# A Mamba block with routed experts: diagonals of B over 32 tokens, and drive matmuls on 64 rows each

**Profile.** One profiled execution on the slowest core, in us unless ns is written; L12 is line 12 of the kernel. 1 busy time (PEld: TensorE's weight loads), 2 busy tenths in 40 slices (PEclk: granted clock), 3 DMA queues, 4 the chain that ended last, 5 costly groups with the idle time before them and its releaser, 6 DMA issues.

```text
span 1097.8 us, 20576 instructions
## 1 busy us (share of the span) xinstructions
PE 767.0 (70%) x6820; PEld 676.2 (62%) x6820; DVE 987.9 (90%) x1509; ACT 614.9 (56%) x813; POOL 682.1 (62%) x287
## 2 busy tenths in 40 slices
PE   3467667766767686868677767676766632699995
PEld 1256566566657575756666666655756631699995
DVE  2499999999999999999999999999999976488885
ACT  4778586757675666557755766576634301233331
POOL 1057666665875577569755966696669453257665
PEclk9679789987988888889886988898788875799998
DMA  2400220051114111311231134103301535444441
GB/s 64 155 20 2 94 85 21 3 154 63 42 60 134 60 48 59 143 43 48 72 130 43 60 74 137 48 36 96 134 8 51 170 104 176 127 131 139 129 139 63
DMA packets 79564, 92.36 MB, mean 84 GB/s; under 512 B 8144, under 2 KB 64800, under 8 KB 79520
## 3 DMA queue, kind: packets, MB, share of 16 engines
q1 hardware_dynamic: 73120, 74.44, 22.5%
q0 software_dynamic: 6400, 17.34, 4.2%
HBM read 66.79 MB, written 20.77 MB: 80 GB/s over the span
## 4 chain that ended last, share of the span: by engine, by line
DVE 64%; issue 14%; PE 9%; DMA 3%; SPq 3%; ACT 2%; DVEq 2%; POOL 2%; POOLq 0%; ACTq 0%
DVE h L1055 45%; DVE diag L885 5%; PE drive L1399 2%; PE y L1412 2%; DVE stat L874 2%; DVE h L972 1%; DVE e_dt L898 1%; PE y L1338 1%; POOL sorted_d L535 1%; DMA h<-mod_rows_d 1%; DMA decay<-sorted_d 1%; DVE du_parts L914 1%; DVEq L1127 1%; DVE dt L903 1%; DVE zs L944 1%
## 5 line engine op out<-in xcount | busy, mean ns | idle before, releaser
L587 POOL TENSOR_TENSOR h<-h,c_rep 128x2048 f32<-128x2048 f32 x125 | 510.3, 4083 | 303.2 <-DVE h L1055 82.6
L1055 DVE TENSOR_TENSOR_SCAN h<-decay,drive 128x512 f32<-128x512 f32 x512 | 580.6, 1198 | 11.0 <-PE drive L1318 8.1
L648 ACT ACTIVATE decay<-dt,a_neg 128x1024 f32<-128x1024 bf16 x256 | 279.1, 1144 | 83.1 <-DVE h L1055 83.0
L1318 PE MATMUL drive<-diag,duT 128*128 128x128 bf16 x2048 | 173.8, 237 | 203.0 <-DVE h L1055 201.1
L1338 PE MATMUL y<-ident_f,h 128*128 128x128 f32 x2048 | 306.8, 315 | 1.1 <-DVE h L1061 0.8
L1338 PEld LDWEIGHTS y<-ident_f,h 128*128 128x128 f32 x2048 | 285.2, 167 | 12.1 <-issue 5.7
L1318 PEld LDWEIGHTS drive<-diag,duT 128*128 128x128 bf16 x2048 | 136.8, 107 | 241.7 <-DVE h L1055 216.4
L609 POOL DMA_INDIRECT out<-h2T,ids x72 | 90.0, 1250 | 65.6 <-DVE h2T L1155 48.8
L535 POOL DMA_INDIRECT sorted_d<-h,slot_i x64 | 72.3, 1130 | 39.7 <-DMA h<-mod_rows_d 17.0
L835 ACT ACTIVATE u<-drive 128x512 f32<-128x512 f32 x72 | 43.0, 597 | 85.0 <-PE drive L1399 84.4
L885 DVE TENSOR_TENSOR diag<-ident_pair,bT 128x2048 bf16<-128x2048 bf16 x64 | 76.0, 1211 | 1.8 <-ACT bT L742 1.8
(11 more groups left out here) (149 smaller groups left out, 820.9 us busy)
## 6 DMA issues: line engine op xcount, KB each, us to landing
c_rep<-c_rows_d SPq DMA_DIRECT2D x64, 512.0 KB, 5.6
decay<-sorted_d SPq DMA_DIRECT2D x72, 128.0 KB
decay<-sorted_d SPq DMA_DIRECT2D x72, 64.5 KB
x_sb<-x_in SPq DMA_DIRECT2D x9, 512.0 KB, 3.6
x<-x_in SPq DMA_DIRECT2D x8, 512.0 KB, 5.2
h<-x SPq DMA_DIRECT2D x8, 512.0 KB, 3.9
h<-mod_rows_d SPq DMA_DIRECT2D x16, 256.0 KB, 11.5
diag<-w_fc_in SPq DMA_DIRECT2D x8, 256.0 KB, 6.3
```

Source lines behind the costliest of these rows:

```text
L587: pool.tensor_tensor(hk, hk, c_rep[:, pair, :, :], ALU.mult).then_inc(s_hc, 1)
L648: last = act.activation(decay[:, DECAY_SLOT[k], s, :], dt[:, half, :], ACT.Exp, scale=a_neg[:, half, 2 * pair + s:2 * pair + s + 1])
L1055: last = dve.tensor_tensor_scan(h[:, k % H_RING, s, t0], decay[:, DECAY_SLOT[k], s, t0], pairs[:, :, s], 0.0, ALU.mult, ALU.add)
L1318: last = pe.matmul(drive[:, b, n * 2 * BLK:(n + 1) * 2 * BLK], duT[:, half, b * BLK_B + n, :], diag[:, pair, b * BLK_B + n, :], start=True ...
```

**Starting point.**

| what | value |
|---|---|
| median of three executions | 1101.32 us |
| the profiled execution, its own time | 1099.98 us |
| its span in the profile | 1097.8 us |
| VectorE (DVE) busy | 987.9 us, 90% |
| TensorE (PE) busy, 6820 matmuls | 767.0 us, 70% |
| TensorE weight loads (PEld) busy | 676.2 us, 62% |
| GpSimd (POOL) busy | 682.1 us, 62% |
| ScalarE (ACT) busy | 614.9 us, 56% |
| granted TensorE clock, mean | 0.852 |

**Computes.**

```python
# x: 16 sequences x 512 tokens x 128; D_INNER 256, D_STATE 16, 8 experts
mod = (silu(c) @ wmod) ...                       # sa, ca, ga, sb, cb, gb
h = layernorm(x) * (1 + ca) + sa
# selective state-space block
x_in, z = split(h.bf16 @ in_proj_w.T)
u = silu(causal_conv(x_in))
proj = u @ x_proj_w.T                            # dt_raw, B, C
delta = softplus(dt_raw @ dt_proj_w.T + dt_proj_b)
for t in tokens:                                 # per channel and state
    state = exp(delta_t * A) * state + (delta_t * u_t) * B_t
    y_t = sum(state * C_t over states)
out = ((y + u * D_skip) * silu(z)) @ out_proj_w.T
x = x + ga * out
h = layernorm(x) * (1 + cb) + sb
# each token through the expert of its largest router logit
x = x + gb * (square(relu(h @ fc[e])) @ proj[e])
```

**Patch.** A diagonal spans 32 tokens instead of 64. The 128 rows of a block now hold two groups of 64: in the lower 64 rows the high part and the rest of 32 tokens of the sequence's first 256, in the upper 64 those of 32 tokens of its last 256. A drive unit is made by 16 matmuls of 64 rows and 64 columns, alternately from the lower and the upper rows; the lower write the unit's first PSUM bank, the upper its second. `diag` has half the elements, and du is written by two products, one for each sequence, in the new order of tokens. The transposes of B come in parts of 32 rows. The weights of the experts, which lie over `diag` in the last turn, have their own name now; four experts are loaded ahead of the last turn's steps, the rest after every second step.

```diff
--- before.py
+++ after.py
@@ -40,9 +40,11 @@
 CHUNKS = BATCH // CH_B
 CT = CH_B * SEQ
 TT = CT // P
-BLK = 64
-NBLK = CT // BLK
-BLK_B = SEQ // BLK
+BLK = 32
+ROWS = P // 2
+BANK_T = SEQ // 2
+BLK_B = BANK_T // BLK
+NBLK = CH_B * BLK_B
 HALVES = DI // P
 PAIRS = STATES // 2
 STEPS = HALVES * PAIRS
@@ -176,16 +178,18 @@
         u = sb("u", [P, 2, HALVES, CT], BF16)
         zs = sb("zs", [P, 2, HALVES, CT], BF16)
         proj = sb("proj", [P, CT], BF16)
+
         bT = sb("bT", [P, NBLK, STATES], BF16)
         v_dt = sb("v_dt", [P, HALVES, CT], BF16)
         e_dt = sb("e_dt", [P, CT], F32)
         l_dt = sb("l_dt", [P, CT], F32)
 
         dt = sb("dt", [P, HALVES, CT], BF16)
-        du_parts = sb("du_parts", [P, NBLK, 2, BLK], BF16)
+        du_parts = sb("du_parts", [P, NBLK, 2, 2, BLK], BF16)
         duT = sb("duT", [P, HALVES, NBLK, P], BF16)
 
-        diag = sb("diag", [P, PAIRS, NBLK, BLK * 2], BF16)
+        late_w = sb("late_w", [P, EXPERTS * 2 * HID], F32)
+        diag = late_w[:, 0:PAIRS * NBLK * BLK].bitcast(BF16).rearrange("p (a k c) -> p a k c", a=PAIRS, k=NBLK)
         c_rep = sb("c_rep", [P, PAIRS, 2, CT], BF16)
         decay = sb("decay", [P, 3, 2, CT], F32)
         h = sb("h", [P, H_RING, 2, CT], F32)
@@ -237,10 +241,9 @@
         pad_i = sb("pad_i", [P, EXPERTS], I32)
         ids = sb("ids", [P, 2, RING], I32)
 
-        assert PAIRS == EXPERTS and NBLK * BLK == 2 * HID
-        weights = diag[:, :, :, :].rearrange("p a b c -> p (a b c)").bitcast(F32).rearrange(
-            "p (e w) -> p e w", e=EXPERTS)
-        flat_weights = weights.rearrange("p e w -> p (e w)")
+        assert PAIRS == EXPERTS and 2 * NBLK * BLK == 2 * HID
+        weights = late_w[:, :].rearrange("p (e w) -> p e w", e=EXPERTS)
+        flat_weights = late_w[:, :]
         tile_w = c_rep[:, :, :, :].rearrange("p a b c -> p (a b c)").bitcast(F32).rearrange(
             "p (n w) -> p n w", w=2 * HID)
 
@@ -374,7 +377,7 @@
             return {"xT": s_hT, "proj": s_proj, "bT": s_bT}[kind], 2 * j + n[0] + 1
 
         block = ctx.enter_context(nc.Block())
-        N_WEIGHTS, N_CONST, LINKS = 10, 19, 15
+        N_WEIGHTS, N_CONST, LINKS = 10, 21, 15
 
 
         @block.sync
@@ -407,6 +410,11 @@
                              c_rows_d[2 * pair:2 * pair + 2, :].rearrange("s t -> (s t)").partition_broadcast(P)
                              ).then_inc(s_c[pair], 16)
 
+            def load_weights(e):
+
+                sp.dma_start(weights[:, e, 0:HID], w_fc[:, e, :]).then_inc(s_wts, 16)
+                sp.dma_start(weights[:, e, HID:2 * HID], w_projT[:, e, :]).then_inc(s_wts, 16)
+
             sp.wait_ge(s_hT, 2)
             sp.dma_start(x_sb[:, :, :], x_v[1]).then_inc(s_x, 16)
             store_c_rows(0)
@@ -440,14 +448,17 @@
                                          [P, TT // CH_B, D])).then_inc(s_gaterow, 16)
                 if prepare:
                     sp.wait_ge(s_crows, 16 * (i + 2))
+                if scan and not prepare:
+
+                    for e in range(EXPERTS // 2, EXPERTS):
+                        load_weights(e)
                 for pair in range(PAIRS):
                     if prepare:
                         sp.wait_ge(s_hc, i * STEPS + PAIRS + pair + 1)
                         spread_c(i + 1, pair)
-                    elif scan:
+                    elif scan and pair % 2:
                         sp.wait_ge(s_drive, 2 * (i * STEPS + PAIRS + pair + 1))
-                        sp.dma_start(weights[:, pair, 0:HID], w_fc[:, pair, :]).then_inc(s_wts, 16)
-                        sp.dma_start(weights[:, pair, HID:2 * HID], w_projT[:, pair, :]).then_inc(s_wts, 16)
+                        load_weights(pair // 2)
             turns(sp, turn)
 
             sp.wait_ge(s_x, 16 * (CHUNKS + 1))
@@ -525,9 +536,10 @@
 
             pool.affine_select(out=earlier[:, :], in_=ones_b[:, :], compare_op=ALU.is_gt, fill=0.0, base=0,
                                pattern=[[1, P]], channel_multiplier=-1).then_inc(s_const, 1)
-            pool.wait_ge(s_const, 16)
-            pool.affine_select(out=ident_pair[:, :, :], in_=ident_pair[:, :, :], compare_op=ALU.not_equal, fill=1.0,
-                               base=-BLK, pattern=[[-1, BLK], [0, 2]], channel_multiplier=1).then_inc(s_const, 1)
+            for n in range(1, P // BLK):
+                pool.wait_ge(s_const, 15 + n)
+                pool.affine_select(out=ident_pair[:, :, :], in_=ident_pair[:, :, :], compare_op=ALU.not_equal, fill=1.0,
+                                   base=-n * BLK, pattern=[[-1, BLK], [0, 2]], channel_multiplier=1).then_inc(s_const, 1)
             pool.tensor_copy(ident_b[:, :], ident_f[:, :]).then_inc(s_const, 1)
             pool.memset(same_run[:, :, 0:1], 0.0).then_inc(s_const, 1)
             def scatter(t):
@@ -685,7 +697,7 @@
                 if not known(n, 1):
                     act.wait_ge(s_duT, 2 * n)
                 act.wait_ge(s_du, n + 1)
-                act.copy(du_parts[:, :, 0, :], du[:, :].rearrange("p (k t) -> p k t", t=BLK)).then_inc(s_high, 1)
+                act.copy(du_parts[:, :, :, 0, :], du[:, :].rearrange("p (k q t) -> p k q t", q=2, t=BLK)).then_inc(s_high, 1)
 
             def copy_duT(j, half, banks):
 
@@ -906,13 +918,19 @@
             def product(j, half):
 
                 dve.wait_ge(s_dt, 2 * j + half + 1)
-                dve.tensor_tensor(du[:, :], dt[:, half, :], u[:, parity(j), half, :], ALU.mult).then_inc(s_du, 1)
+                for b in range(CH_B):
+                    t0 = slice(b * SEQ, (b + 1) * SEQ)
+                    last = dve.tensor_tensor(du[:, t0].rearrange("p (n q t) -> p q n t", n=BLK_B, q=2),
+                                             dt[:, half, t0].rearrange("p (q n t) -> p q n t", q=2, n=BLK_B),
+                                             u[:, parity(j), half, t0].rearrange("p (q n t) -> p q n t", q=2, n=BLK_B),
+                                             ALU.mult)
+                last.then_inc(s_du, 1)
 
             def low_part(j, half):
 
                 dve.wait_ge(s_high, 2 * j + half + 1)
-                dve.tensor_tensor(du_parts[:, :, 1, :], du[:, :].rearrange("p (k t) -> p k t", t=BLK),
-                                  du_parts[:, :, 0, :], ALU.subtract).then_inc(s_low, 1)
+                dve.tensor_tensor(du_parts[:, :, :, 1, :], du[:, :].rearrange("p (k q t) -> p k q t", q=2, t=BLK),
+                                  du_parts[:, :, :, 0, :], ALU.subtract).then_inc(s_low, 1)
 
             def early_part(j, k):
                 if k == 8.5:
@@ -1234,10 +1252,13 @@
                         dst = claim(banks, f"bT{b}", i, j, i - 1)
                         pe.wait_ge(s_proj, 2 * j + b + 1)
                         for n in range(BLK_B):
-                            for up in range(2):
-                                last = pe.matmul(dst[up * BLK:(up + 1) * BLK, n * STATES:(n + 1) * STATES],
-                                                 proj[0:STATES, (b * BLK_B + n) * BLK:(b * BLK_B + n + 1) * BLK],
-                                                 ident_b[0:STATES, 0:STATES], start=True, stop=True)
+                            for part in range(P // BLK):
+
+                                wide = 2 * BLK if n == 0 and part == 0 else BLK
+                                t0 = b * SEQ + part // 2 * BANK_T + n * BLK
+                                last = pe.matmul(dst[part * BLK:part * BLK + wide, n * STATES:(n + 1) * STATES],
+                                                 proj[0:STATES, t0:t0 + wide], ident_b[0:STATES, 0:STATES],
+                                                 start=True, stop=True)
                         done(last, f"bT{b}")
                 if k in (11, 14):
                     half = int(k == 14)
@@ -1257,7 +1278,8 @@
                     pe.wait_ge(s_low, 2 * j + half + 1)
                     for n in range(BLK_B):
                         last = pe.transpose(dst[:, n * P:(n + 1) * P],
-                                            du_parts[:, b * BLK_B + n, :, :].rearrange("p a t -> p (a t)"), ident_b[:, :])
+                                            du_parts[:, b * BLK_B + n, :, :, :].rearrange("p q a t -> p (q a t)"),
+                                            ident_b[:, :])
                     last.then_inc(s_full[banks.bank(name)], 1)
 
             def finish_part(i, f, k, banks):
@@ -1314,10 +1336,12 @@
                     unit = 2 * (i * STEPS + k) + b
                     if not known(unit, 2):
                         pe.wait_ge(s_scan, unit - 1)
+
                     for n in range(BLK_B):
-                        last = pe.matmul(drive[:, b, n * 2 * BLK:(n + 1) * 2 * BLK],
-                                         duT[:, half, b * BLK_B + n, :], diag[:, pair, b * BLK_B + n, :],
-                                         start=True, stop=True)
+                        for q in range(2):
+                            rows, at = slice(q * ROWS, (q + 1) * ROWS), 2 * (q * BANK_T + n * BLK)
```

(2 more changed lines are left out.)

**Forecast.** VectorE was taken to bound the chunk turns. From 1101.3 us, less 32.6 for diagonals, plus 2.7 for du, 3 for new waits and 2 for the first chunk, came 1076.4 us; predicted 1076, range 1065 to 1098.

**Effect.** Run time went down by 2.7%.

The changed kernel takes 1071.70 us (median of four, 1070.26 to 1072.59); the kernel before, beside it, 1101.57 us (1100.98 to 1102.14). The ratio is 0.9728, with a 95% interval of 0.9711 to 0.9744. The profiled span falls from 1097.8 to 1068.5 us.

What follows compares the result with a forecast made beforehand.

Steps and rivals of the forecast that it cites:

- What bounds the turns: Seven chunk turns: VectorE sets the time, its scans idle only 2.9 us between 160 and 880 us, if TensorE stays ahead.
- The price of half a product: VectorE's diagonal products: 1,024 elements take about 700 ns instead of 1,210, about 170 ns fixed; 64 save 32.6 us.
- du in two products: VectorE: each of 16 du products becomes two of 512 elements, 0.17 us more each, together 2.7 us added.
- New waits for TensorE: Drive units of 16 small matmuls, 0.5 to 1.1 us, overrun the waits in fullest steps and at low clock: 3 us added.
- The place with room: TensorE's 201.1 us of waits for scans before its drive matmuls: the 16-matmul units mostly fit in there.
- The first chunk: First chunk's diagonals are not wholly on the path, so 2 us of the saving is taken back.
- The way to the other side: Drive matmuls: row groups don't overlap, small cost as full, 154 to 270 us extra; about 1126 us; chance of slower 0.13.

**Why the prediction was right.**

Forecast were 1076 us (1065 to 1098) and faster; measured were 1071.7 us, a ratio of 0.9728 (0.9711 to 0.9744).

**Main cause.** Through the turns of the chunks VectorE has next to nothing to wait for (busy for 98% of the time from first to last scan), and the change halves its diagonal products: 64 of them fall from 1.21 to 0.675 us, 34.2 us in all, with 1.1 us more for du. VectorE's busy time from first to last scan fell by 29.5 us, and that stretch by 28.5 us. In a test on the kernel before, the products of seven of the eight chunks left out half of their blocks and TensorE's work stayed as it was. That brought it from 1099.57 to 1071.51 us, and its turns (799.3 us from first to last scan) to those of the changed kernel (799.6; before 828.1). Making 62 of the diagonal products a second time in the changed kernel cost 35.2 us.

**What bounds the turns.** Said was: VectorE. That held, and held after the change: its scans sat idle for 10.4 us in the whole kernel, 11.0 before.

**The price of half a product.** Said was 0.70 us, from a fixed part of about 170 ns; that part and half of the rest give 0.69 us, and measured were 0.675, so the 64 gave 34.2 us and not 32.6. The fixed part was taken from products with f32 output (1,211 ns for 1,024 elements, with 16-bit inputs, and 692 ns for 512, all f32), and it was mis-sized. The two sizes of the diagonals, whose inputs and output are all 16-bit, now give 1,024 elements in 1,211 - 675 = 536 ns, 0.52 ns each, and leave 139 ns fixed. The products of du, with 16-bit inputs and f32 output, take (1,212 - 681) / 512 = 1.04 ns each, so 16-bit inputs alone did not halve the slope. The Trainium skill, "VectorE: DVE Perf Modes" (Side-by-side), has a two-operand product of 16-bit tensors at two elements a cycle beside about 150 cycles of start; the halved slope agrees. By that page a product of 1,024 would be (512 + 150) / 0.96 = 690 ns, an estimate; the trace has 675, and that decides.

**du in two products.** Said was 2.7 us more; VectorE's busy time for du grew by 1.1 us (19.4 to 20.5). The term took the full length of two products, at 0.69 us each. They took 0.681 us, and a product begins before the one ahead of it has ended in the trace (32 x 0.681 = 21.8 us of lengths fill 20.5 us), so the term was 1.6 us too large.

**New waits for TensorE.** Said was 3 us. From first to last scan VectorE's waits for TensorE grew from 8.1 to 9.2 us: those before scans stayed at 8.1 us, and 1.1 us came new in four waits for the output projection. At 1.9 us this was the largest miss of the sum. A drive unit, the matmuls for one sequence in one step, was put at 0.5 to 1.1 us, though the 21 ns of a small matmul cited beside it give 0.34 us for 16. It took 0.41 us at a granted clock of 1.00 and 0.61 us at 0.50. The small cost can't be put down to the row groups alone. With the same 16 narrow matmuls on all 128 rows a unit took 0.64 us at full clock, and the kernel 1068.17 us beside the changed kernel's 1069.7, no more than with row groups. The place with room was TensorE's wait for the scans (201 us), and it swallows 0.2 us a unit either way.

**The first chunk.** Said was that its diagonals are not wholly on the path, 2 us less gain. 3.2 us were saved on the six that are built ahead of the first scan, and that scan started 2.0 us earlier than before (53.1 for 55.1 us). In the test that left the first chunk's products whole it started 1.0 us earlier as well, at 54.1 us. So between 1.2 us and all of the 3.2 stayed hidden; the step holds, and its size is not settled. Behind the last scan the changed kernel needed 1.2 us more (215.8 for 214.6 us). Two tests with the same code there needed 213.2 and 213.4 us, so this is spread from run to run.

**The way to the other side.** It held that small matmuls cost as much as wide ones, 76 ns or more each, so that 154 to 270 us more of TensorE's work would reach the scans in part. The condition failed: at full clock 16 on all rows took 0.64 us, 40 ns each, as long together as 8 wide ones; in row groups they took 0.41 us, 26 ns each. Even 65 us more of TensorE's work on the drives cost nothing when it came in the same number of matmuls. The Trainium skill, "TensorEngine Tiling (Array Packing)" (Key Properties), says that different tiles can load weights and multiply in parallel; 0.64 against 0.41 us with nothing but the rows changed agrees, though no run here separates it from a cheaper load of half the rows.

**What to carry to other kernels.**

When one engine is busy nearly without a gap, what a change does to that engine's work is nearly the whole answer: count its instructions by form, take the fixed and the running part of each from two sizes in the trace, with inputs and output of the same types, and let the other engines' changes count only where they exceed their waits. Work that lies ahead of the first scan is not worth its full length: six products made a second time there, some 0.6 us each, moved the first scan by 1.1 us at most. Before a difference of 1 or 2 us in one piece is explained, look at that piece in a run that does not touch it: here it moved by up to 2.6 us. Issuing more matmuls can have a second price beside their time: with the drives issued twice, TensorE stood still in mid-unit. Such a stand shows as an "issue" wait inside a run of equal matmuls; the count of instruction transfers alone does not show it.

**What the runs showed of the hardware beyond that.**

The kernels run the turns of five of the eight chunks as one loop. Between 380 and 680 us, some three turns of that loop, the kernel before shows no instruction transfer; the changed kernel shows 29:

```profile
q8 instruction: 29, 0.48, 0.7%
```

The looped instructions are thus held after their first pass in the kernel before and fetched again in every turn in the changed one. Over the whole span there are 26 packets of queue q8 in the kernel before (6,820 matmuls), 75 in the changed one (9,124 matmuls) and 107 when the changed kernel's drive matmuls were issued twice (13,220 matmuls). In the changed kernel this cost nothing that the scans show. With 13,220 matmuls TensorE stood for up to 4.9 us in mid-unit and the kernel lost 10.1 us. TensorE's busy time on the drives, 176.6 us, was nearly that of a kernel that lost nothing (174.8 us, with the changed kernel's number of matmuls on all 128 rows). The Trainium skill, "Runtime: NRT & Kernel Launch" (Instruction fetch mechanics), tells of a small instruction store filled in blocks, of crossing a block as mostly hidden, and of a taken branch out of the held blocks as a stall. The repeated transfers agree with a loop that is too long to be held. The stands do not look like the branch: they fell inside a unit, with no branch at that place in the kernel, and the longest, 4.88 us, in the second turn, which lies outside the loop. If they come from the fetch, crossing a block was not hidden there; that was not tried.
